# AdaLN and bit-quantised FFN: five output stores from ScalarE's queue to SyncE's, behind the last DMA transpose

**Profiler page.** The page is one execution under the profiler, slowest core; times in us unless marked ns, Lnnn a source line. Parts: engine busy times, 40 slices in busy tenths (PEclk is TensorE's granted clock), DMA queues, the critical chain, the costliest instruction groups (busy, mean ns, idle before and its releaser), DMA issues.

```text
span 62.8 us, 1211 instructions
## 1 busy us (share of the span) xinstructions
PE 57.5 (92%) x381; PEld 43.3 (69%) x381; DVE 43.9 (70%) x114; ACT 39.4 (63%) x81; POOL 37.0 (59%) x51
## 2 busy tenths in 40 slices
PE   3999889999999949999999999999999999999920
PEld 1357788898899726567777766866668669999900
DVE  2210400896996408999999999998999979967730
ACT  0250496649286776999996966856588196983300
POOL 5000000277998999969798788768868586540000
PEclk9999999999999999999999999999999999999999
DMA  0599999999829964995699959999998999512352
GB/s 0 185 291 294 322 375 364 401 367 313 97 53 199 35 147 93 193 196 109 130 191 161 199 104 187 274 37 317 259 186 217 210 198 220 175 57 96 129 193 84
DMA packets 27356, 12.02 MB, mean 191 GB/s; under 512 B 21571, under 2 KB 27094, under 8 KB 27350
## 3 DMA queue, kind: packets, MB, share of 16 engines
q1 hardware_dynamic: 24852, 9.57, 72.9%
q10 hardware_dynamic: 2498, 2.37, 11.7%
HBM read 4.60 MB, written 2.10 MB: 107 GB/s over the span
## 4 chain that ended last, share of the span: by engine, by line
PE 81%; DMA 9%; SPq 2%; issue 2%; DVE 1%
PE banks L641 22%; PE banks L701 22%; PE banks L673 22%; DMA x_sb<-in_x_dram 9%; PE banks L632 9%; PE banks L714 2%; PE banks L694 2%; SPq L165 1%; DVE x_sb L503 1%; PE banks L727 1%; SPq L189 1%; PE banks L657 0%
## 5 line engine op out<-in xcount | busy, mean ns | idle before, releaser
L262 POOL TENSOR_SCALAR gq<-g,g_inv 128x1024 f16<-128x1024 f32 x15 | 16.8, 1122 | 4.7 <-DVE g_inv L498 4.0
L331 ACT ACTIVATE g<-banks,h_scale 128x1024 f32<-128x1024 f32 x15 | 16.5, 1112 | 4.7 <-PE banks L673 4.6
L489 DVE TENSOR_REDUCE g_max<-g 128x1 f32<-128x1024 f32 x15 | 17.9, 1206 | 0.0
L673 PE MATMUL banks<-w1T,yqT 128*128 128x512 bf16 x64 | 16.1, 379 | 0.9 <-issue 0.9
L701 PE MATMUL banks<-w2T,gqT 128*128 128x256 bf16 x128 | 16.0, 273 | 0.0
L641 PE MATMUL banks<-cw,xxT 128*128 128x256 f32 x64 | 15.6, 382 | 0.0
L243 POOL TENSOR_SCALAR y_i<-y,y_inv 128x256 int8<-128x256 f32 x16 | 8.8, 563 | 11.0 <-DVE y_inv L465 10.5
L701 PEld LDWEIGHTS banks<-w2T,gqT 128*128 128x128 f16 x128 | 12.5, 98 | 2.4
L641 PEld LDWEIGHTS banks<-cw,xxT 128*128 128x128 f32 x64 | 11.7, 190 | 1.7
L316 ACT ACTIVATE xxT<-banks,q 128x128 f32<-128x128 f32 x32 | 8.9, 372 | 6.2 <-DVE q L536 3.2
L673 PEld LDWEIGHTS banks<-w1T,yqT 128*128 128x128 bf16 x64 | 6.2, 98 | 6.4 <-issue 1.5
(11 more groups left out here) (52 smaller groups left out, 36.7 us busy)
## 6 DMA issues: line engine op xcount, KB each, us to landing
w_f<-in_L_ffn_w_dram SPq DMA_DIRECT2D x2, 1024.0 KB, 9.8
out_dram<-x_sb ACTq DMA_DIRECT2D x7, 256.0 KB, 2.6
x_sb<-in_x_dram SPq DMA_DIRECT2D x4, 256.0 KB, 5.0
x_sb<-in_x_dram SPq DMA_DIRECT2D x2, 512.0 KB, 11.6
cw<-in_L_cond_W_dram ACTq DMA_DIRECT2D x1, 256.0 KB, 6.3
gqT<-gq SPq DMA_TRANSPOSE x12, 3.7
cw<-in_L_cond_W_dram ACTq DMA_DIRECT2D x1, 128.0 KB, 2.8
yqT<-yq SPq DMA_TRANSPOSE x8, 2.7
```

The lines of the kernel that those rows point to most:

```text
L262: nc.gpsimd.tensor_scalar(gq[:, s, :], g[:, s, :], g_inv[:, t:t + 1], G_BASE, ALU.mult, ALU.add).then_inc(gq_ok, 1)
L331: nc.scalar.activation(g[:, s, :], h_ps[t % 2].rearrange("p b n -> p (b n)"), ACT.Gelu_apprx_tanh, scale=h_scale[:, t:t + 1]).then_inc(g_o ...
L489: nc.vector.tensor_reduce(g_max[:, t:t + 1], g[:, t % G_SLOTS, :], AX.X, ALU.max, apply_absolute_value=True).then_inc(g_max_ok, 1)
L673: last = nc.tensor.matmul(h_ps[t % 2][:, n, :], yqT[:, p, (t % U) * C + c, :], w1T[:, n * KH:(n + 1) * KH, c, :], start=c == 0, stop=c == ...
```

**Starting point.**

- Median of 3 runs: 64.89 us (64.48 to 65.5)
- The profiled execution: its time: 64.56 us
- Its span: 62.8 us
- TensorE matmul busy: 57.5 us (92%)
- VectorE, ScalarE, GpSimd busy: 43.9, 39.4, 37.0 us
- Chain that ended last: TensorE 81%, DMA 9%
- Stores, issue to landing: 1.7 to 3.7 us, median 2.2
- DMA transposes of g, issue to landing: 3.2 to 5.4 us, median 3.7

**Task.**

```python
def _L0_cond_ref(v, q, W3, b3, W2, b2):          # v: (16, 128, 256), q: (16, 128)
    q_emb = relu(q @ W3 + b3)
    x = (n * v + sum(v, axis=1)) * q_emb[:, None, :]      # n = 128
    return relu(x @ W2 + b2)

def _bitlinear(x, w):
    # x: rounded to integers up to 127 by each row's largest value
    # w: rounded to -1, 0, 1 by the mean of abs(w)
    return einsum('bsd,hd->bsh', act_quant(x), weight_quant(w))

def _L0_ffn_ref(x, w1, w2):                      # w1: (1024, 256), w2: (256, 1024)
    return _bitlinear(gelu(_bitlinear(x, w1)), w2)

x = x + _L0_ffn_ref(_L0_cond_ref(x, cond, W3, b3, W2, b2), w1, w2)
```

**Patch.** The five stores of tiles 4 to 13 are taken out of ScalarE's program. SyncE's program gets them, behind its twelve transposes of g and behind a wait for the landing of the last of these (tile 11), and ahead of the store of tile 14. The stores of tiles 0 to 3 and of tile 15 stay on ScalarE's queue. Sizes, data and the number of stores are the same.

```diff
@@ SyncE's program
             turn_g(9)
             turn_g(10)
             turn_g(11)
+            last = TURNED_BY_PE - 1
+            sp.wait_ge(gT_in[last % G_SLOTS], 16 * (last // G_SLOTS + 1))
+            for t in range(4, B - 2, U):
+                store(sp, t, t + U)
             store(sp, B - 2, B - 1)
             sp.wait_ge(stored, 16 * (B // U + 1))
@@ ScalarE's program
             gelu(12)
             scale_of_o(9)
             scale_of_h(7)
-            store_pair(5)
             gelu(13)
             scale_of_o(11)
             gelu(14)
-            store_pair(7)
             scale_of_o(13)
             last_gelu()
             turned_g(12)
-            store_pair(9)
             turned_g(13)
             turned_g(14)
-            store_pair(11)
             scale_of_o(14)
             scale_of_o(15)
             last_turned_g()
-            store_pair(13)
             store(act, B - 1, B)
```

**Forecast.** The prediction took TensorE to bound the kernel at the change, with ScalarE's issues hidden and the stores drained in time. The terms summed to 0 us on the path, giving 64.8 us, range 64.2 to 65.6 us.

**Effect.** New time over old: 1.053, so slower.

| | before | after |
|---|---|---|
| Executions, us | 64.48, 64.89, 65.5, 68.8 | 67.6, 67.76, 67.87, 67.97 |
| Median | 65.19 us | 67.81 us |
| Profiled execution: its time, its span | 64.56, 62.8 us | 67.6, 65.8 us |

The ratio is 1.053, with a 95% interval of 1.046 to 1.060: slower, and outside the predicted range of 64.2 to 65.6 us. (A ratio leaves out executions that lie over 1.5% above the fastest of their kernel, so the 68.8 us of the kernel before is not in it.)

What follows compares the result with a forecast made beforehand.

Steps and rivals of the forecast that it cites:

- the chain of waits runs through TensorE at the change: From the second layer's first product to its last, TensorE bounds without a gap; near the end 24 matmuls take 2.62 us.
- ScalarE's issues are hidden: Around its four gelus ScalarE loses five stores; about 0.4 us gained per issue only turns into longer idle time.
- the sum on the path is 0 us: Over the stretch of the moved stores, the change adds or saves 0 us on the path, leaving 64.8 us.
- three stores drain in 2.4 us: On SyncE's queue, tiles 4 to 9 go out as three 256 KB stores, draining in about 2.4 us, until 57.5 to 58.5.
- the last store lands as before: At the end, tile 15's store stays on ScalarE's queue, is issued at about 60.6 us and lands as before.
- The last transpose was to land at 54 to 55 us: On SyncE, g's last three transposes issue from 46.89 to 51.37 us; with 3.6 us to landing, the last arrives then.
- the one level of 64.8 us: Whole kernel: time forecast with 0 us added on the path; within 2%: 0.90.
- The rival that was named: At the end, five stores, 4 us or more, still fill the DMA engines: 1.5 us later; slower by over 2%: 0.06.

**Why the prediction was wrong.**

**The main cause of the measured outcome.** The kernel after was measured 5.3% slower because TensorE's rate rose late, at about 13 us instead of about 5, and not because of the stores: the stretch in which they lie took 16.79 us in both kernels. The profiled execution shows the late rise, and the times of the three others, all within 0.4 us of it, agree. The 16 products that mix x took 0.225 us each in place of 0.111. The first product with w1 therefore started at 25.97 us instead of 22.95, and everything behind kept this distance of 3.02 us to the end. Executed again, the unchanged kernel after took 64.57 us once and 68.13 to 68.59 us three times; on another chip 63.79 to 65.39 us four times and 67.98 and 68.59 us twice. The kernel before has the same two levels of time: over all executions 10 of 34 took 67.97 us or more, and the others at most 66.07 (one of 154.85 us is left out). No profile of one of its long executions exists, so that they too are late rises is inferred. With ten warm-up matmuls in place of six, no execution of 20 took more than 66.44 us, and the medians were 65.58 us with the stores on SyncE's queue and 65.74 us with them on ScalarE's.

**How the 3.02 us add up.** The first products with W2 start at 11.73 us instead of 9.26, 2.47 us late. These 16 take 4.27 us instead of 3.46, another 0.81 us, and in them the rate rises. Of these 3.28 us, 0.13 is given back where the kernel before waited for x at 16 us (its weight load for 0.26 us, and eight products took 1.02 us instead of 0.89), and 0.15 in the gap ahead of the first product with w1 (0.91 us before, 0.76 after). That leaves 3.02 us within the rounding.

**What the prediction had right.** It said that the chain of waits runs through TensorE at the change, that ScalarE's issues are hidden, and that the sum on the path is 0 us. Take the stretch from the product that opens o of tile 4, at 43.31 us in the kernel before, to the last output. It took 16.79 us in the kernel before, 16.79 us in three profiles of the kernel after (46.33 to 63.12 us in the first), and 16.80 us in both kernels with the longer warm-up and in the one with a single moved store. The first moved store was issued at 46.85 us in the kernel before, so what the change does to TensorE's chain lies in this stretch: none to 0.01 us. From the last output to the end of the span it took 2.6 to 2.7 us in all of these profiles. It said that three stores drain in 2.4 us; they took about 2.2 us. It said that the last store lands as before; it did, in 1.7 us.

**A size that was off.** The last transpose was to land at 54 to 55 us. On the clock of the kernel before, the stores left at 56.06 - 3.02 = 53.04 us, 1 to 2 us sooner. The prediction added the 3.6 us to landing to the end of the issues, at 51.37 us, but they count from the start of an issue, and the last one started at 50.1 us. In the kernel after it started at 52.9 us and the stores that waited for its landing left 3.2 us later. That only gave more room.

**The step that failed.** The step was to add 0 us on the path near the stores to the one level of 64.8 us, as if everything ahead of them took the same time in each execution. The prediction took the profiled execution of the kernel before for every execution, and read it from 38 us on. Its range of 64.2 to 65.6 us had room for jitter round one level, and none for a second level 3 to 4 us higher that belongs to both kernels. The three times that it knew, 64.48 to 65.5 us, were all of the lower level; the fourth of the kernel before, 68.8 us, came with the result. What was measured in place of nothing is 3.02 us, all of it ahead of 26 us. The sign stood in the trace of the kernel before: its rate rose in the midst of the first eight products that mix x (1.40 us for the eight, against 1.16 us at full rate), just behind a warm-up of 2.74 us. With the rise so close behind the warm-up, it was worth asking whether it comes there every time; the later runs showed that it doesn't.

**The rival that was named** (the last transpose lands late, or the stores drain slowly and fill the DMA engines at the end, 66.4 us) did not happen. Its number came closer to the measured 67.81 us than the forecast did, but by luck: the time was lost in another place, and only the stages of the two traces tell the two apart.

**What stays open.** In the first comparison all four executions of the kernel after were late and one of four of the kernel before. In all later ones it was 5 of 10 of the kernel after, and 8 of 20 if the kernels with one store moved and with the wait taken out are counted too, against 9 of 30 of the kernel before. That is compatible with chance alone; with the first comparison it is 9 of 14 against 10 of 34, and a shift of the odds by the edit isn't excluded. Nor is a small gain: on the second chip the early executions of the kernel after had a median of 64.59 us (four) against 65.22 us (eight), while the medians with ten warm-up matmuls lie only 0.16 us apart. No stage of a profile shows such a gain. Why the rate rises early in one execution and late in the next stays open too.

**To carry to other kernels.**

Lay the two chains side by side and find the first stage whose start is shifted: if it is shifted before the changed instructions have any part in it, what they were meant to do isn't the cause, whatever the ratio and its narrow interval say. Whether the edit moves the start in some other way is then a question for more executions of both kernels, unchanged. Four executions that agree within 0.4 us can all be of one level; where a kernel begins with a short warm-up, look at how long the first matmuls take, and give the range the second level if the rise falls among them. To compare two edits behind such a start, lengthen the warm-up in both, which took the second level away in 20 of 20 executions here. It has a price: the kernel before had a median of 65.74 us with ten warm-up matmuls, against 65.09 us of the thirteen short executions with six beside it.

**What the runs showed of the hardware.**

The moment at which TensorE's rate doubled varied between kernels with the same program ahead of it, and between executions of one kernel: by about 4 us with one store moved, at about 5 us in the kernel before, by 6 us with the wait for the last transpose taken out, at about 13 us in two profiles of the kernel after and at about 5 us in a third. In the late case TensorE was busy without a pause from 4 to 12 us and stayed slow. The Trainium skill, "TensorE: Matmul & The Clock Gate", section "What's actually happening", says that the throttled state is the default, that activity releases it, and that the monitor's window runs freely and doesn't restart with the kernel, so that the number of slow matmuls changes from run to run. In that the unchanged kernel after, with both levels, agrees. That activity releases the throttle doesn't by itself explain the late case, where TensorE stayed slow through 8 busy us; here the measurement decides, and what held the rate down stays open.

The granted clock doesn't show it. For the kernel after TensorE's stretches read (us, busy and matmuls, granted clock, DMA share, GB/s)

```profile
4.00:8.00 4.00, 4.00 (x16) 1.00 0.88 260
8.00:12.00 4.00, 4.00 (x19) 1.00 1.06 376
```

and for the kernel before

```profile
4.00:8.00 4.00, 3.57 (x23) 1.00 0.94 290
```

The granted clock is 1.00, the 2.4 GHz level, in all of them, while 16 matmuls are all that 4 us hold in one and 23 fit into 3.57 us in the other. The products that mix x took 0.225 us each against 0.111, which is half the rate, as the 1.2 GHz level would give. Here the durations of like matmuls told the state, and the granted clock did not.

The time also has a smaller spread, from 63.7 to 66.1 us with six warm-up matmuls, among the executions of the lower level. One part of it can be seen: TensorE waited 1.4 us for the first DMA transposes of g in the kernel after's execution of 64.97 us, and not at all in the kernel before's of 64.56 us.
